# A wavelet convolution block with vector quantization: VectorE's maximum moved one step later, five clipped tiles instead of three, ScalarE's copies in shorter runs, and later choice, addition and stores

**Trace summary.** How to read it: one execution, slowest core, us unless ns; L and a number is a source line. 1 busy time by engine, 2 the same in 40 slices (tenths; PEclk the granted TensorE clock), 3 DMA queues, 4 the chain that set the end, 5 groups by cost and what they waited for, 6 DMA issues and landing times.

```text
span 2166.2 us, 26664 instructions
## 1 busy us (share of the span) xinstructions
PE 1907.1 (88%) x6144; PEld 1135.6 (52%) x6144; DVE 1426.6 (66%) x5465; ACT 1344.5 (62%) x3090; POOL 1285.1 (59%) x1483
## 2 busy tenths in 40 slices
PE   7999999989989999898999899998999899994553
PEld 6654674456644666455744566446654467442221
DVE  5323576777667667676767776676776767667665
ACT  3335667757667566766667576675667576665552
POOL 1001466746758467656767467674676557675886
PEclk9999999999999999999999999999999999995555
DMA  6522563336533464244633464334642345321222
GB/s 193 174 61 62 134 165 94 79 104 156 132 74 77 128 162 115 71 103 118 174 85 84 109 156 124 85 75 130 168 110 69 101 122 153 78 50 39 61 58 49
DMA packets 138446, 231.94 MB, mean 107 GB/s; under 512 B 40368, under 2 KB 69552, under 8 KB 138288
## 3 DMA queue, kind: packets, MB, share of 16 engines
q1 hardware_dynamic: 105200, 178.80, 30.0%
q0 software_dynamic: 32768, 50.92, 11.1%
q10 hardware_dynamic: 320, 0.52, 0.1%
HBM read 151.73 MB, written 24.13 MB: 81 GB/s over the span
## 4 chain that ended last, share of the span: by engine, by line
PE 35%; DVE 25%; ACT 17%; issue 12%; DMA 6%; POOL 3%; SPq 1%; ACTq 0%; DVEq 0%; POOLq 0%
PE ring L1008 29%; ACT yst L1185 6%; DVE idx L1579 6%; PE score L931 4%; DVE best L1572 4%; ACT best L1175 4%; DMA picked<-pairs,idx 3%; DMA xnat<-in_x 3%; POOL picked L1725 2%; DVE picked L1594 2%; DVE lean L1590 2%; DVE prod L1589 2%; DVE ha L1461 1%; DVE bands L1516 1%; DVE bands L1512 1%
## 5 line engine op out<-in xcount | busy, mean ns | idle before, releaser
L1725 POOL DMA_INDIRECT picked<-pairs,idx x1024 | 1004.4, 981 | 570.9 <-DVE idx L1579 375.3
L931 PE MATMUL score<-cst,yst 98*128 98x512 f32 x1024 | 634.4, 628 | 132.2 <-DVE top L1572 122.5
L1572 DVE CUSTOM_DVE_ANT_0 best<-score,best 128x256 f32<-128x256 f32 x1024 | 418.9, 416 | 464.9 <-ACT best L1175 459.5
L1008 PE MATMUL ring<-hfp,wring 128*128 128x512 f32 x2160 | 601.0, 412 | 3.0 <-ACT hfp L1259 3.0
L1175 ACT ACTIVATE best<-score 128x256 f32<-128x256 f32 x1024 | 369.4, 380 | 354.6 <-DVE idx L1579 207.8
L1008 PEld LDWEIGHTS ring<-hfp,wring 128*128 128x128 f32 x2160 | 410.3, 191 | 119.1 <-issue 13.9
L1008 PE MATMUL ring<-ha,wfull 128*128 128x512 f32 x896 | 452.3, 612 | 18.3 <-DVE ha L1461 12.2
L1579 DVE FIND_INDEX8 idx<-top,best 128x8 uint32<-128x256 f32 x1024 | 425.6, 419 | 0.0
L1185 ACT CAST yst<-bands 32x256 fp32r<-32x256 f32 x1024 | 410.5, 401 | 12.3
L931 PEld LDWEIGHTS score<-cst,yst 98*128 98x128 f32 x1024 | 209.6, 207 | 345.8 <-DVE top L1572 230.8
L1008 PE MATMUL ring<-hb,wfull 128*128 128x512 f32 x736 | 366.7, 609 | 13.0 <-DVE hb L1461 12.0
(11 more groups left out here) (154 smaller groups left out, 1631.1 us busy)
## 6 DMA issues: line engine op xcount, KB each, us to landing
wring<-wparts SPq DMA_DIRECT2D x119, 384.0 KB, 3.6
hfp<-hfp SPq DMA_DIRECT2D x96, 255.0 KB
yst<-yl SPq DMA_DIRECT2D x512, 32.0 KB
picked<-pairs,idx POOLq DMA_INDIRECT x1024
out<-ync SPq DMA_DIRECT2D x128, 128.0 KB
xnat<-in_x SPq DMA_DIRECT2D x112, 128.0 KB, 3.4
wfull<-in_weights SPq DMA_DIRECT2D x32, 384.0 KB, 3.2
sidep<-hfp SPq DMA_DIRECT2D x96, 127.5 KB, 2.9
```

Source lines behind the costliest of these rows:

```text
L931: nc.tensor.matmul(score[bank][:, :], yst[0:KST, j % 2, g, wp], cst[0:KST, :], start=True, stop=True).then_inc(s_tile, 1)
L1008: t = nc.tensor.matmul(ring[GBANK[key]][:, :, :], w[rows], src[rows], start=(i == first), stop=(i == last))
L1572: nc.vector.tensor_tensor_reduce(out=best[:, n % SLOTS_R, :], in0=score[bank][:, 0:PAIRS], in1=best[:, n % SLOTS_R, :], scale=1.0, scalar= ...
L1725: nc.gpsimd.indirect_dma_start(picked[:, n % SLOTS_G, w * ROW:(w + 1) * ROW], None, pairs[v % 2][:, :], bass.IndirectOffsetOnAxis(idx[:, c ...
```

**Old kernel.**

- median of 3 executions: 2165.95 us (2161.68 to 2169.92)
- the profiled execution's own time: 2168.29 us
- span of its profile: 2166.2 us
- mean granted TensorE clock: 0.928 of full speed
- PE (TensorE matmul) busy: 1907.1 us, 88%
- PEld (TensorE weight load) busy: 1135.6 us, 52%
- DVE (VectorE) busy: 1426.6 us, 66%
- ACT (ScalarE) busy: 1344.5 us, 62%
- POOL (GpSimd) busy: 1285.1 us, 59%
- the `gather` calls on POOL: 1004.4 us, 1024 of 981 ns

**Reference program.**

```python
def conv_block(x):                       # 8,128,128,32 -> the same shape
    LL, LH, HL, HH = dwt_haar(x)         # four bands of 64 x 64
    hf = concatenate([LH, HL, HH])
    x1 = lrelu(conv(lrelu(conv(hf, w15)), w25))      # 5x5
    x2 = lrelu(conv(lrelu(conv(hf, w13)), w23))      # 3x3
    x3 = lrelu(conv(lrelu(conv(hf, w12)), w22))      # 2x2
    y = x1 + x2 + x3
    y = lrelu(conv(y, wd1)); y = lrelu(conv(y, wd2)); y = lrelu(conv(y, wd3))   # dilation 2
    phf = sigmoid(conv(y, wca)) * hf
    z = batchnorm(conv(concatenate([LL, phf]), wcb))
    return idwt_haar(z * sigmoid(z), conv(phf, whf), HL, HH)

def quantize(x):                         # 512 codes of 32 channels
    xf = x.reshape(-1, 32)
    dists = sum(xf ** 2) - 2.0 * xf @ codebook.T + sum(codebook ** 2)
    return codebook[argmin(dists, axis=1)].reshape(x.shape)

x = x + conv_block(group_norm(x))        # 32 groups of one channel
x = x + quantize(group_norm(x))
```

**Patch.** VectorE now issues `maximum` of a tile one tile step later in its program (`fresh`), and `index` one step after that; both are caught up at the ends of the runs. `best` has five buffers instead of three; to make room, `prod` is written in place into the gathered rows, and `rows2` shares memory with `best`. ScalarE's `stack_high` is cut from two calls of four copies into four calls of two copies, after tiles 0 to 3 of each group of eight. ScalarE's edge copies no longer follow the evacuation at once: they are owed, and made after a later tile's `rise` or ahead of the next evacuation. `gather` comes one step later, `select` two steps later in its group, `add` almost a group later, and the stores one step later (the last one of an image three). VectorE no longer waits for `s_add` ahead of each sixteenth maximum.

```diff
@@ -46,7 +46,7 @@
 ROW = 3 * CH + 1
-SLOTS_G, SLOTS_R = 3, 3
+SLOTS_G, SLOTS_R = 3, 5
 ABSENT = 3.0e38
@@ -391,6 +391,9 @@
+FOLLOWS = {("w13", 0): ("w13", 3), ("w13", 3): ("w12", 0)}
 HOLD = 0.5
@@ -471,7 +474,6 @@
         idn = sb("idn", [P, P])
-        rows2 = sb("rows2", [P, P])
         gmean = sb("gmean", [P, P])
@@ -509,8 +511,8 @@
         picked = sb("picked", [P, SLOTS_G, JTILES * ROW])
-        prod = sb("prod", [P, JTILES, CH])
         best = sb("best", [P, SLOTS_R, PAIRS])
+        rows2 = best[:, 0, 0:P]
         lean = sb("lean", [P, 2, JTILES])
@@ -816,9 +818,9 @@
                             stack(v, t // JTILES + 1)
-                        if t == 7 and v:
+                        if t == 10 and v:
                             store(v - 1, XCHUNKS - 1)
-                        if t % CTILES == 9 and t > CTILES:
+                        if t % CTILES == 10 and t > CTILES:
                             store(v, t // CTILES - 1)
@@ -925,7 +927,7 @@
                 if t % JTILES == 0:
-                    pe.wait_ge(s_ysth, 2 * (JN * v + j + 1))
+                    pe.wait_ge(s_ysth, BLK * (JN * v + j + 1))
                     pe.wait_ge(s_yst[j % 2], STACKED * ((JN // 2) * v + j // 2 + 1))
@@ -1073,17 +1075,14 @@
-            def packed_copy(tiles, both):
-                near = (0, 3) if both else (0,)
-                for group in near:
-                    src, dst = EDGES[group // 2][1:]
-                    for shift in range(2):
-                        to = abs(group - shift)
-                        t = nc.scalar.copy(tiles[1][to * CH:(to + 1) * CH, dst, PAD:PAD + ROWS],
-                                           tiles[0][group * CH:(group + 1) * CH, src,
-                                                    PAD + shift:PAD + shift + ROWS])
+            def packed_copy(tiles, group):
+                src, dst = EDGES[group // 2][1:]
+                for shift in range(2):
+                    to = abs(group - shift)
+                    t = nc.scalar.copy(tiles[1][to * CH:(to + 1) * CH, dst, PAD:PAD + ROWS],
+                                       tiles[0][group * CH:(group + 1) * CH, src,
+                                                PAD + shift:PAD + shift + ROWS])
                 return t
@@ -1095,17 +1094,6 @@
                         .then_inc(s_free, 1)
-                    if half == 1 and n == "w12":
-                        wait(act, s_rims, b)
-                        for packed in ("w13", "w12"):
-                            act.wait_ge(s_leaky, len(LEAKY) * 2 * b + GROUP[packed, 1] + 1)
-                            packed_copy(LEAKY_TILE[packed], packed == "w13").then_inc(s_edge, 1)
-                    elif half == 1 and n in HAS_EDGE and n != "w13":
-                        act.wait_ge(s_leaky, len(LEAKY) * 2 * b + g + 1)
-                        edge_copy(LEAKY_TILE[n]).then_inc(s_edge, 1)
-                    if half == 1 and n == "w25":
-                        act.wait_ge(s_sum, 2 * b + 2)
-                        edge_copy(hb).then_inc(s_yedge, 1)
                 elif n == "wca":
@@ -1125,6 +1113,21 @@
+            def edges(b, n, group=0):
+                if n in ("w13", "w12"):
+                    wait(act, s_rims, b)
+                    act.wait_ge(s_leaky, len(LEAKY) * 2 * b + GROUP[n, 1] + 1)
+                    t = packed_copy(LEAKY_TILE[n], group)
+                    if group or n == "w12":
+                        t.then_inc(s_edge, 1)
+                elif n == "w25":
+                    act.wait_ge(s_sum, 2 * b + 2)
+                    edge_copy(hb).then_inc(s_yedge, 1)
+                else:
+                    act.wait_ge(s_leaky, len(LEAKY) * 2 * b + GROUP[n, 1] + 1)
+                    edge_copy(LEAKY_TILE[n]).then_inc(s_edge, 1)
             def block_of(par, j, rows=slice(0, P)):
@@ -1175,13 +1178,14 @@
-            def stack_high(v, par, j, part):
+            def stack_high(v, par, j, quarter):
+                part = quarter // 2 * 2
                 if j >= 2:
                     act.wait_ge(s_tile, TILES * v + JTILES * (j - 1))
                 elif v:
                     act.wait_ge(s_tile, TILES * (v - 1) + JTILES * (JN - 1 + j))
-                for g in range(BLK):
+                for g in (quarter % 2 * 2, quarter % 2 * 2 + 1):
                     t = nc.scalar.copy(yst[part * CH:(part + 1) * CH, j % 2, g],
@@ -1276,6 +1280,7 @@
                 v = b - 1
+                owed = None
                 for i, step in enumerate(PLAN):
@@ -1285,8 +1290,8 @@
                             high(v, 1 - par, j)
-                        for part in (0, 2):
-                            stack_high(v, 1 - par, 0, part)
+                        for quarter in range(BLK):
+                            stack_high(v, 1 - par, 0, quarter)
                     elif quant and what == "bias2":
@@ -1296,9 +1301,12 @@
                         rise(v, step[1], BANK[step])
+                        if owed is not None:
+                            edges(b, *owed)
+                            owed = FOLLOWS.get(owed)
                         j, k = step[1] // JTILES, step[1] % JTILES
-                        if k in (1, 3) and j + 1 < JN:
-                            stack_high(v, 1 - par, j + 1, k - 1)
+                        if k < BLK and j + 1 < JN:
+                            stack_high(v, 1 - par, j + 1, k)
                         if k == 0 and j + 2 < JN:
@@ -1315,7 +1323,15 @@
                             if last == i:
+                                if owed is not None and owed[0] in CHAIN:
+                                    edges(b, *owed)
+                                    owed = None
                                 evacuate(b, key)
+                                if key[0] in (*CHAIN[:-1], "w13") and key[1] == 1:
+                                    owed = (key[0], 0)
+                                while owed is not None and not quant and (owed[0] != "w12" or key == ("w12", 1)):
+                                    edges(b, *owed)
+                                    owed = FOLLOWS.get(owed)
                                 if key == ("wcb", 0):
@@ -1381,7 +1397,7 @@
                     dve.wait_ge(s_yl, JN * (n - 2) + 2 * k + 2)
-                    dve.wait_ge(s_ysth, 2 * (JN * (n - 2) + 2 * k + 2))
+                    dve.wait_ge(s_ysth, BLK * (JN * (n - 2) + 2 * k + 2))
                 js = slice(2 * k, 2 * k + 2)
@@ -1566,8 +1582,6 @@
                 n = TILES * v + t
-                if t % CTILES == 0:
-                    wait(dve, s_add, HALVES * v + t // JTILES - 2)
                 dve.wait_ge(s_rise, n + 1)
@@ -1586,8 +1600,9 @@
                 dve.wait_ge(s_gather[n % SLOTS_G], 128 * (n // SLOTS_G + 1))
-                after(nc.vector.tensor_tensor(prod[:, :, :], rows[:, :, 2 * CH:3 * CH], y, ALU.mult), s_lean, 3 * n + 1)
-                after(nc.vector.tensor_reduce(lean[:, 0, :], prod[:, :, :], AXIS.X, ALU.add), s_lean, 3 * n + 2)
+                prod = rows[:, :, 2 * CH:3 * CH]
+                after(nc.vector.tensor_tensor(prod, prod, y, ALU.mult), s_lean, 3 * n + 1)
+                after(nc.vector.tensor_reduce(lean[:, 0, :], prod, AXIS.X, ALU.add), s_lean, 3 * n + 2)
                 after(nc.vector.tensor_tensor(lean[:, 1, :], lean[:, 0, :], rows[:, :, 3 * CH], ALU.is_gt),
@@ -1595,7 +1610,7 @@
                 v = b - 1
-                pending = None
+                fresh = pending = None
                 if quant:
@@ -1613,17 +1628,21 @@
                         n, t, bank = (v if what == "tile" else v - 1), step[1], BANK[step]
-                        maximum(n, t, bank)
+                        if fresh is not None:
+                            maximum(*fresh)
                         if pending is not None:
                             index(*pending)
-                        pending = n, t, bank
-                        if t % JTILES == 4 and t > JTILES:
+                        pending, fresh = fresh, (n, t, bank)
+                        if t % JTILES == 6 and t > JTILES:
                             select(n, t // JTILES - 1)
-                        if what == "tile" and t == 2 and n:
+                        if t == 6 and n:
                             select(n - 1, HALVES - 1)
                         if t in RUN_ENDS:
-                            index(*pending)
-                            pending = None
+                            maximum(*fresh)
+                            if pending is not None:
+                                index(*pending)
+                            index(*fresh)
+                            fresh = pending = None
                     elif nxt and what == "haar":
@@ -1788,14 +1807,16 @@
                             gather(*pending)
-                        pending = n, t
+                        pending, fresh = fresh, (n, t)
                         if t in RUN_ENDS:
-                            gather(*pending)
-                            pending = None
```

(15 more changed lines are left out.)

**After the run.** Run time went down by 3.3%.

The changed kernel took 2094.03 us (2091.26 to 2098.22, 4 executions) against 2165.64 us of the kernel before: a ratio of 0.9671, 95% interval 0.9645 to 0.9697, or 71.6 us.

What follows compares the result with a forecast made beforehand. TensorE was taken as the limit before the last stretch, GpSimd in it. From 2166 us, 1 us for an addition, 22 us off bank waits, 3 us off activations and 6 us charged gave 2148 us, between 2122 and 2176 us.

Steps and rivals of the forecast that it cites:

- The terms of the sum: Whole kernel: 0 + 1 - 22 - 3 + 6 = -18 us, from 2166 us to 2148 us.
- The last stretch: Last image's score tiles alone: GpSimd sets the pace, 11.21 us per eight tiles; nothing gained, or 1 us more.
- The waits for a bank: Seven rounds, TensorE behind VectorE's maximum: a little under half of 53.3 us goes, about 22 us.
- charged 6 us for banks that the late maximum frees later: Each maximum stands behind whatever lies between two tile steps, so its bank is freed later: 6 us more.
- 53.3 us as all that the change could give back: Before the last stretch: TensorE's waiting for banks freed by VectorE's maximum, some 7.6 us in each of seven rounds.
- 3 us for another: Convolutions' results reach VectorE's activation without waiting for the latest maximum: perhaps 3 us less.
- a run of 1.64 us: One run of ScalarE copies that delays a clip; runs of half that length were among the sources of the 22 us.
- The strongest way to the other side: Banks freed one step later, maxima behind waiting activations: TensorE's 53.3 us grow by half, about 2190 us; chance of slower 0.17.

**Why the prediction was wrong.**

**The direction was right, and the size was 4 times too small.** Forecast was 18 us less, to 2148 us; measured were 71.6 us less, to 2094.0 us, ratio 0.9671 (0.9645 to 0.9697). The terms of the sum were too small on both sides, and whole classes of TensorE's time were not in it.

**The main cause.** Three parts of the change carry 70 us between them, added one after the other to the kernel before: ScalarE's edge copies out from behind the evacuations 27.7 us (ratio 0.9872 when done alone), GpSimd's gather one tile step later 24.5 us, and five clipped tiles instead of three 17.8 us. In this order the later choice, additions and stores ahead of the gather give 2.6 us, the product in place with a wait left out 4.5 us, the shorter runs of stacked copies 0.6 us, and VectorE's later maximum costs 6.5 us; each of these four lies between intervals that overlap (for the late maximum a second measurement of the changed kernel, ratio 0.9687, makes the cost clear). The sizes depend on what else is there: taken out of the changed kernel alone, the gather is worth some 40 us, the edge copies 30 us, the buffers 3 to 7 us, and the later choice, additions and stores 29 us, since the later gather and maximum need them. The later gather without the later choice was not run.

**The last stretch: right.** The prediction had GpSimd as the limit of the stretch in which the last image's score tiles run alone, at 11.21 us for eight tiles, and nothing to gain. It took 212.3 us before and 211.3 us after, with a step of 11.40 us for eight tiles at one place of the trace. All else, 69.5 us, came from the seven rounds.

**The waits for a bank: the net near, by luck.** The prediction took 22 us off TensorE's 53.3 us there and charged 6 us for banks that the late maximum frees later, 16 us net. They fell by 19.5 us, from 53.2 to 33.7 us, counting those ahead of transposes. But with the maximum put back to its own step they are 11.6 us, and the kernel takes 2087.8 us: the other parts take off 41.6 us, not 22, and the late maximum costs 22.1 us, not 6. The two errors cancel.

**The step that failed: 53.3 us as all that the change could give back.** TensorE was idle for 135.5 us in the rounds, and the prediction looked at one class of its waits, with 3 us for another. The waits for the convolutions' activations fell by 16.1 us (18.4 us on the line that writes most of them) where 3 us were forecast, those for the scaled codes at the start of a quantization by 12.2 us, and those for the bands that GpSimd weights by 4.6 us; those for statistics grew by 13.1 us. They hang on the same in-order programs: a clip, a gather or a choice that stands ahead of them and waits is theirs too. With the late maximum alone the waits for activations fall from 24.4 to 6.6 us; with the later choice, additions and stores alone those for the scaled codes fall from 24.1 to 15.4 us. In all, idle time fell by 46.0 us.

**The second omission: TensorE's busy time was held to be fixed.** It fell by 23.5 us in the rounds for the same matmuls. Behind its longer waits the granted clock was at half (1.2 GHz) for 3.4 or 6.8 us: 20 such stretches and 85.3 us before, 14 and 54.6 us after, which at full clock is 15.4 us less; the other 8 us are unexplained. Of the 20 stretches, 19 begin within 1.5 us of the end of a wait of 1.9 us or more, and of the 14, 11 do. With transposes in one of the waits the time at half clock fell by 17.1 us and the kernel did not get faster (2088.0 us against 2087.8 us), but they add 9.6 us of work, so whether the clock is a reserve by itself is not shown.

**The edge copies were seen and priced too low.** The prediction named them beside the stacked copies and took its size from a run of 1.64 us. Six copies of 1.0 us stood in one row, 6.1 us, once in each round, and each row held TensorE for 3.2 to 3.5 us: 22.7 us of the 53.2 us, from one place of the program. Cutting the 1.64 us runs in two is worth nothing (2088.2 us with them uncut in the changed kernel, ratio 0.9653, within noise of 0.9671). The longest wait of VectorE, 6.1 us, is not even one of these: there ScalarE waits 3.9 us for a load of the next image, and TensorE loses less than 0.5 us by it. The rows to look up were TensorE's own longest waits, seven of 3.2 us and more at the same place of seven rounds.

**The gather was not priced at all.** The prediction said of the last stretch that GpSimd's work stays as it is, and had no term for GpSimd in the rounds. The work does stay there too; its order does not. With the gather alone at its old step in the changed kernel the time is 2134.9 us, some 40 us more, and 24 us of these lie in 17 of 128 tiles, around the weighting of the bands, for which TensorE then waits 11.4 us instead of 1.4 us. For the other 17 us the cause isn't settled.

**The strongest way to the other side** had banks freed later, TensorE's waits for them grown by half, and 2190 us. With the late maximum alone they do grow by that much, from 53.2 to 76.4 us, and the time stays (ratio 1.0008, 0.9996 to 1.0020), because the waits for activations fall by 17.8 us: the condition was right and the price left out its other side. The late maximum also needs the later choice beside it: with choice, additions and stores at their old steps in the changed kernel VectorE waits 155.0 us for gathered rows instead of 19.0 us, and the time is 2123.1 us.

**What to carry to other kernels.**

Where in-order engines hand work to each other by a fixed interleaving, sum the bottleneck engine's idle time by every releaser before naming a ceiling, and ask of each part that moves (also on an engine that isn't the limit) what stands behind it in its own program. List the bottleneck engine's longest waits with their places: one that comes back in each round points at one place of the program, here a row of copies that made 22.7 us of waits. The longest wait of another engine may cost nothing. A place where the bottleneck waits for a lagging engine is worth trying a change of order in a few tiles. Parts that move a producer later need the consumer moved with them; test them as a set, and each alone in the finished kernel, since one may be a cost that the others hide, and a part that measures nothing may be two large effects that cancel.

**What the runs showed that was not expected.**

- A change of order by one tile on GpSimd, with no work removed, is worth 24.5 us where the maximum is at its own step and some 40 us in the changed kernel, of 2130 us.
- The late maximum alone moves 23 us of TensorE's waits onto the banks and 18 us off the activations, and the time stays within 0.2%.
- The best times measured are those with the maximum at its own step, 2087.8 us (0.9641, 0.9625 to 0.9658), and with the stacked copies in runs of four, 2088.2 us; against the changed kernel's two measurements, 0.9671 and 0.9687, the first is ahead of the second measurement clear of both intervals, and overlaps with the first.
- Eight transposes an image cut the time at half clock in the rounds from 44.4 to 27.3 us, and the time of the kernel did not change.
